# Product rows and token numbers in rings of eight slots, and ranks ahead of the projection

### What is the reference?

```python
x = x + ga * attn(layernorm(x) * (1 + ca) + sa)
h = layernorm(x) * (1 + cb) + sb
probs = softmax(h @ gate_w.T + gate_b)            # 8 experts
topi = top_k(probs, 2)
cw = einsum('bske,bsk->bse', one_hot(topi, 8), probs[..., :2])
for e in range(8):
    y = relu(h @ w1[e] + b1[e])
    y = relu(y @ w2[e] + b2[e])
    out = out + cw[..., e:e+1] * (y @ w3[e] + b3[e])
x = x + gb * out
```

### What was edited?

The rings of `ys` and `tokx` get eight slots instead of four. `ys` now lies over both batches of the tile of x, and VectorE waits for the additions of eight slots earlier. In TensorE's order of the four chunks, `rank(c)` stands ahead of `project_out(c + 2)` instead of behind it.

```diff
+RING = 8
...
-        ys = xs[:, 0].rearrange("p (n t) f -> p n t f", t=SUBS)
-        tokx = t3[:, 6 * SLOT:6 * SLOT + 4 * SUBS].bitcast(u32).rearrange("p (n t) -> p n t", t=SUBS)
+        ys = xs[:, :, :, :].rearrange("p b (n t) f -> p (b n) t f", t=SUBS)
+        tokx = t3[:, 6 * SLOT:6 * SLOT + RING * SUBS].bitcast(u32).rearrange("p (n t) -> p n t", t=SUBS)
...
             for c in range(CHUNKS):
                 back(c)
+                rank(c)
                 if c + 2 < CHUNKS:
                     project_out(c + 2)
-                rank(c)
...
-                if s >= 4:
-                    dve.wait_ge(added[s % 2], added_to(s - 4))
-                v.tensor_copy(tokx[:, s % 4, :], tags[:, :, R_TOK].bitcast(u32)).then_inc(wsel_ready, 1)
+                if s >= RING:
+                    dve.wait_ge(added[s % 2], added_to(s - RING))
+                v.tensor_copy(tokx[:, s % RING, :], tags[:, :, R_TOK].bitcast(u32)).then_inc(wsel_ready, 1)
...
-                if s >= 4:
-                    dve.wait_ge(added[b], added_to(s - 4))
+                if s >= RING:
+                    dve.wait_ge(added[b], added_to(s - RING))
...
-                        last = v.scalar_tensor_tensor(ys[:, s % 4, t, :], ps[:, 4 + 2 * b + u, (t % 2) * H:(t % 2 + 1) * H],
+                        last = v.scalar_tensor_tensor(ys[:, s % RING, t, :], ps[:, 4 + 2 * b + u, (t % 2) * H:(t % 2 + 1) * H],
...
-                                         bass.IndirectOffsetOnAxis(tokx[:, s % 4, t:t + 1], 0),
-                                         ys[:, s % 4, t, :], None, compute_op=ALU.add).then_inc(added[s % 2], 16)
+                                         bass.IndirectOffsetOnAxis(tokx[:, s % RING, t:t + 1], 0),
+                                         ys[:, s % RING, t, :], None, compute_op=ALU.add).then_inc(added[s % 2], 16)
```

### What did one profiled run look like?

The page is one execution under the profiler, slowest core; times in us unless marked ns, Lnnn a source line. Parts: engine busy times, 40 slices in busy tenths (PEclk is TensorE's granted clock), DMA queues, the critical chain, the costliest instruction groups (busy, mean ns, idle before and its releaser), DMA issues.

```text
span 1893.0 us, 36578 instructions
## 1 busy us (share of the span) xinstructions
PE 1718.7 (91%) x14364; PEld 789.0 (42%) x14364; DVE 1622.2 (86%) x2044; ACT 1377.2 (73%) x2531; POOL 489.7 (26%) x560
## 2 busy tenths in 40 slices
PE   6886999999999999999999999999999861699995
PEld 3452333333333333333333333333333441589774
DVE  7868899999999999999999999999995285478663
ACT  4550588888888888888888888888888631465552
POOL 3541123211233211231000001000000057365655
PEclk8895699999999999999999999999999975799997
DMA  4558013452254443236313112300000134698984
GB/s 156 175 132 140 18 58 100 96 134 75 81 114 119 115 81 102 75 92 154 103 36 63 29 51 55 58 19 13 13 14 16 34 105 178 223 259 257 238 233 46
DMA packets 130358, 192.18 MB, mean 102 GB/s; under 512 B 21702, under 2 KB 98060, under 8 KB 125708
## 3 DMA queue, kind: packets, MB, share of 16 engines
q1 hardware_dynamic: 113708, 168.75, 32.3%
q0 software_dynamic: 16480, 21.11, 5.9%
HBM read 91.53 MB, written 93.29 MB: 98 GB/s over the span
## 4 chain that ended last, share of the span: by engine, by line
PE 70%; DVE 8%; DMA 7%; POOL 6%; issue 4%; ACT 3%; SPq 1%; POOLq 0%; DVEq 0%; ACTq 0%
PE ps L761 29%; PE ps L739 24%; PE ps L726 12%; DMA out<-xs,t 5%; POOL out L1665 4%; DVE small L1270 2%; PE ps L854 2%; POOL sorted_rows L1647 2%; ACT t L1025 1%; DVE parts L1191 1%; PE ps L686 1%; ACT t L1005 1%; PE ps L676 1%; DMA q<-q_parts 1%; PE ps L650 1%
## 5 line engine op out<-in xcount | busy, mean ns | idle before, releaser
L1270 DVE TENSOR_REDUCE small<-ps 128x2 f32<-128x1024 f32 x1024 | 1248.4, 1225 | 45.4 <-PE ps L726 38.8
L1025 ACT ACTIVATE t<-ps 128x512 f32<-128x512 f32 x1024 | 555.1, 595 | 87.4 <-PE ps L739 69.5
L1025 ACT ACTIVATE prob<-ps 128x512 f32<-128x512 f32 x1024 | 556.4, 597 | 77.6 <-PE ps L739 60.0
L739 PE MATMUL ps<-q,k 50*128 50x512 f32 x2048 | 536.7, 501 | 1.9 <-DMA q<-mrows 1.9
L726 PE MATMUL ps<-k,q 48*128 48x512 f32 x2048 | 444.7, 413 | 20.7 <-DVE small L1270 13.2
L739 PEld LDWEIGHTS ps<-q,k 50*128 50x128 f32 x2048 | 208.3, 184 | 432.5 <-ACT t L1025 199.9
L761 PE MATMUL ps<-t,vall 128*17 128x256 f32 x4096 | 323.0, 387 | 8.8 <-ACT t L1005 8.8
L761 PE MATMUL ps<-prob,vall 128*17 128x256 f32 x4096 | 322.2, 387 | 0.6 <-ACT prob L1025 0.6
L726 PEld LDWEIGHTS ps<-k,q 48*128 48x128 f32 x2048 | 210.0, 192 | 40.3 <-DVE small L1270 31.5
L1569 POOL CAST mparts<-small 128x8 fp32r<-128x8 f32 x64 | 10.5, 192 | 746.8 <-DVE small L1277 746.8
L1665 POOL DMA_INDIRECT out<-xs,t x92 | 148.1, 1610 | 118.7 <-DMA out<-xs,t 51.4
(11 more groups left out here) (182 smaller groups left out, 1474.5 us busy)
## 6 DMA issues: line engine op xcount, KB each, us to landing
sorted_rows<-pad_row SPq DMA_DIRECT2D x72, 520.0 KB, 6.8
wx<-w_parts SPq DMA_DIRECT2D x23, 1538.0 KB
k<-k_parts SPq DMA_DIRECT2D x48, 256.0 KB, 9.5
q<-q_parts SPq DMA_DIRECT2D x192, 64.0 KB, 2.9
hs<-sorted_rows SPq DMA_DIRECT2D x23, 520.0 KB, 10.2
q_parts<-parts SPq DMA_DIRECT2D x16, 512.0 KB, 6.5
k_parts<-parts SPq DMA_DIRECT2D x16, 512.0 KB, 7.3
raw<-w SPq DMA_DIRECT2D x24, 256.0 KB
```

The costliest lines, as they stand in the source:

```text
L739: mm(bank_of(i, j), k6[h, n // CHUNKS % 2, r, k * P:(k + 1) * P], q6[h, n % 3, r, :], start=True, stop=True).then_inc(st_mm[j], 1)
L1025: nc.scalar.activation(prob[k % 2][:, 2 * r + j, :], bank_of(i, j), ACT.Exp, scale=HD ** -0.5).then_inc(exp_done, 1)
L1270: v.tensor_reduce(mx[n % 2][:, t, r, :, kb], pair_of(i), AX.X, ALU.max).then_inc(max_done, 1)
```

### How fast was the old version?

| | before |
|---|---|
| median of the runs | 1893.02 us |
| the profiled execution | 1894.93 us, span 1893.0 us |
| busy PE, DVE, ACT, POOL | 91%, 86%, 73%, 26% |
| GpSimd's additions L1665 | 92, first 1645.54, last starts 1884.65 us |
| DMA share 1650 to 1700, 1700 to 1750, 1750 to 1800, 1800 to 1850 | 0.96, 0.90, 0.92, 0.80 |

### Faster or slower?

The edit saved 0.81% of the run time.

The changed kernel takes 1875.67 us (median of five runs, 1874.82 to 1883.45) against 1893.02 us for the five runs of the kernel before that were taken with it. The ratio is 0.9919, 95% interval 0.9898 to 0.994, that is 11 to 19 us less.

A forecast was written before the change was run, and what follows sets the result against it. From 1645 us the prediction took GpSimd's 92 additions as the chain, some 172 of 241 us, the rest mostly waiting for landings. 1893 less 4 less 2 plus 1 gave about 1888 us, range 1879 to 1898.

The forecast's parts named there:

- TensorE would run through the slots up to 15 us sooner: In the slots: with VectorE's four waits at the token numbers (15.6 us) removed, TensorE runs up to 15 us sooner.
- the direct gain: GpSimd's additions: after the first round they wait for products only once, 4.3 us at 1835 us; that wait goes.
- The term that was put at 4 us: GpSimd's one 4.3 us wait for products at 1835 us, counted as 4 us less in the sum.
- the last additions would land sooner: Tail of the slots: weight loads end earlier, last additions land nearer 3 us waits than 8 to 10; 1 to 3 us.
- The rival: Expert changes: earlier weight loads make three or four awaited landings take 9 to 10 us, not 4 to 6; 1900 us; slower 0.20.
- the rank costs 0 to 1 us: Rank ahead of the projection: later projections delay VectorE by a us or two, mostly taken up; 0 to 1 us lost.
- a shorter wait for the sent rows: VectorE after the rank: its 3.83 us wait for the sent rows mostly takes up the later projections' delay.

The follow-up runs named there:

- the second series of runs: The four experiment kernels, run on one chip against the kernel before, which took 1895.62 us there (median of 35 runs).

### Why the prediction had the side and missed the size

The main cause: with four slots of token numbers VectorE stood at the copy of the next slot's numbers until additions of four slots earlier had landed (15.6 us in four waits), and TensorE and the products came late with it. With eight it never waits there, and the time from GpSimd's first addition to the start of its last falls from 239.1 to 228.0 us. With the token numbers alone at eight that stretch took 227.1 us and the kernel 0.9925 of its time before (0.9899 to 0.9951); with the rank alone moved the stretch took 243.3 us and the kernel 0.9997 (0.9984 to 1.001). The profile before was the shortest of three with four slots of token numbers (239.1, 242.7 and 243.3 us, against 228.0, 227.9 and 227.1 with eight); on average over three and three the stretch lost 14.0 us.

**That TensorE would run through the slots up to 15 us sooner: right.** The products of the last slot started 228.1 us after those of the first before and 214.4 us after the change (1872.00 - 1643.86, 1849.27 - 1634.85), 13.7 us sooner. Before, three rounds of two slots took 21.1, 26.2 and 25.9 us where the others took 18.3 to 19.8; after, every round took 19.4 to 19.8 us. The Trainium skill, in Perfetto Trace Analysis, Optimization Strategy, says that consistent bubbles, the same gap repeating on the engine that should be saturated, can mean too little SBUF or PSUM for the next tile, the buffer count among the reasons. This case agrees in part: the gaps went when a ring of 16 bytes a partition and slot got longer, but VectorE's waits were four, of 1.35 to 5.98 us, in 23 slots and not the same gap repeating.

**That GpSimd hardly waits for products, beyond the first round only once, 4.3 us at slot 18, and that this is the direct gain: this step failed.** It took the list of waits at its word, which put 51.4 us to the landing of additions. Of these, 8.9 us were waits for products: slots 6, 8 and 14 waited too, 2.41, 4.20 and 2.33 us, under the name of a DMA. The landings that they had to await had come 3.0 to 4.1 us before they started. Their first additions started 1.34, 1.15 and 1.15 us after VectorE had begun the slot's products, much as at slot 18 (1.14), where the trace does name VectorE. In two further traces of kernels with four slots of token numbers the four distances are 1.33 to 1.34, 1.15, 1.14 to 1.15 and 1.14 to 1.15 us, and there the trace names VectorE at slot 6 in the one and at slot 14 in the other. So the waits for products at these four slots were 13.3 us and not 4.3, and the change leaves 3.2. The term that was put at 4 us measured 10.0 (11.3 on average over three and three traces).

**That the last additions would land sooner, worth 1 to 3 us: right in part, and mostly used up.** The waits for a landing ahead of slots 15 and 19 fell from 10.12 to 7.15 and from 4.85 to 2.99 us; the three waits behind slot 19 had been about 2.9 already. Against that the waits ahead of slots 7 and 13 grew from 0.30 to 2.00 and from 1.27 to 2.07 us, and the 92 additions themselves took 150.3 us instead of 148.1. Everything in the slots beyond the four gaps comes to 1.1 us less.

**The rival, that earlier weight loads would slow the landings: not seen, and its ground was misread.** It had awaited additions land in 4 to 6 us at three or four changes of expert. Of the eight waits for the slot just before, only one lay there (4.85 us, slot 19); four took 7.5 to 10.1 us already and three about 3. After the change DMA share from 1700 to 1800 us was 0.96 and 0.94 instead of 0.90 and 0.92, and the four long waits did not grow by more than 0.3 us (slot 3 8.18 to 8.26, slot 9 9.53 to 9.19, slot 11 7.50 to 7.79, slot 15 10.12 to 7.15). From issue to landing the additions of the even slots, the only ones whose landings the trace after has, took 8.3 us before and 7.9 after (medians). The Trainium skill says in DMA: Bandwidth & Descriptors, Issuing engines are not separate DMA queues, that transfers started by different engines run on the same 16 DMA engines and interleave. That is why the rival was to be feared; no run here separates the weight loads from other reasons for a late landing.

**That the rank costs 0 to 1 us: right.** VectorE's new waits for the projection (1.77 and 1.03 us) are taken up, as foreseen, by a shorter wait for the sent rows. From the first projected rows to the first addition it is 148.22 us before and 148.13 after.

**What the prediction did not have: 8.9 us ahead of all this.** The first projected rows came at 1488.40 us in the profile after, 1497.32 before. In six traces whose code to that point computes the same work they came between 1488.40 and 1499.01 us, and the kernel before, unchanged, moved by 2.6 us from one profile to another. The profile after was the earliest of six. Part of it goes with TensorE's clock, which rose to its full level in the window from 205 us after and in that from 220 us before: at the half level (1.2 GHz) a window of 5 us holds some 30 matmuls, at the full one (2.4 GHz) some 50, and GpSimd's second preparation of maxima shortly behind it starts 5.2 us sooner (235.23 against 240.41 us) where the first had started at nearly the same time (192.98 against 192.67). The rest, some 3 us, gathers at about 0.11 us in each of the 30 attention steps that follow; what causes it stays open. So the 17.4 us between the first medians are more than the longer ring is shown to give: the ring of token numbers alone gave 13.3 us in the medians of the second series of runs (1895.62 less 1882.34). The early stretch cannot be counted as a gain: with the rank alone moved the first projected rows came at 1491.44 us, second earliest of the six, and yet the kernel took the time of the kernel before (1895.20 against 1895.62 us). That it is chance is not shown either; a share of a few us that belongs to the full change is not excluded by the intervals.

### What carries over to other kernels?

Where an engine waits for several semaphores, don't take its releaser from the list of waits: lay its start beside the end of each candidate, item by item. One that had ended long before did not release it; take the one at a constant distance. A stall of a producer is worth what its consumers lose at every item where they had caught up, not the one wait that carries the producer's name. And when two rings share a wait, ask which buffer is written first: here the small one, written a round ahead of the large one, did all the blocking that the traces show, and lengthening it alone gave the gain.

### What did the runs show of the hardware?

TensorE's clock rose to its full level at a moment that differed by some 7 us between two executions of one program (an estimate from the means of the two windows): within the window from 210 us in one profile of the kernel before (mean granted clock 0.65 there) and within that from 220 us in another (mean 0.92). TensorE was busy through the whole 5 us window ahead of it in both, and the last idle time that the traces show before the rise ended at 200.43 and 199.32 us.

From issue to landing GpSimd's additions took 3.5 to 10.5 us in the kernel before, median 7.6. From 1847 us on, where the DMA share had fallen to 0.43 (1850 to 1893 us), they took 3.5 to 4.2 us. But 3.8 or 3.9 us also stand, at shares of 0.80 to 0.96, for the first additions of slots 3, 9, 11 and 15, issued after a pause of 7.5 to 10.1 us. Which of the two, the load or the additions still under way, sets the time is not shown.
